# Second attention: the last tile's output ahead of the FFN keys, and the norm weight folded into the output weight

**Profiler page.** One profiled execution on the slowest core, in us unless ns is written; L12 is line 12 of the kernel. 1 busy time (PEld: TensorE's weight loads), 2 busy tenths in 40 slices (PEclk: granted clock), 3 DMA queues, 4 the chain that ended last, 5 costly groups with the idle time before them and its releaser, 6 DMA issues. The chain is left out here.

```text
span 963.3 us, 24400 instructions; the slowest of 8 cores (952.5 to 963.3 us)
## 1 busy us (share of the span) xinstructions
PE 825.8 (86%) x9472; PEld 585.0 (61%) x9472; DVE 775.7 (81%) x1584; ACT 610.0 (63%) x1105; POOL 475.7 (49%) x746
## 2 busy tenths in 40 slices
PE   1678889879888853799999899989999999899984
PEld 0324666646666632466677677767776777677763
DVE  7998889335888765789989998898889988988852
ACT  1574878766554401667777677767786777677750
POOL 7045344123222135776566566557655656556610
PEclk9999999999999985999999999999999999999995
DMA  6500000000000030323115212522251334221300
GB/s 185 163 1 1 3 3 3 3 1 1 1 1 1 1 110 0 88 54 81 45 45 174 70 45 73 153 64 59 75 155 48 82 92 118 68 61 45 80 11 17
DMA packets 38216, 54.91 MB, mean 57 GB/s; under 512 B 7632, under 2 KB 20430, under 8 KB 37326
## 3 DMA queue, kind: packets, MB, share of 16 engines
q1 hardware_dynamic: 31334, 42.79, 16.6%
q10 hardware_dynamic: 6760, 10.48, 3.3%
HBM read 21.45 MB, written 0.33 MB: 23 GB/s over the span
## 5 line engine op out<-in xcount | busy, mean ns | idle before, releaser
L1863 PE MATMUL PR<-Wqkv,XA 128*128 128x512 f32 x360 | 180.2, 610 | 9.7 <-ACT sqb L1675 7.7
L862 DVE TENSOR_REDUCE mxh<-pS 128x1 f32<-128x512 f32 x160 | 98.5, 680 | 10.7 <-PE pS L660 10.4
L1570 POOL TENSOR_TENSOR qc<-qc,t2q 128x512 f32<-128x512 f32 x60 | 75.2, 1274 | 51.9 <-DVE t2q L2135 51.8
L567 ACT ACTIVATE PT<-pE 128x512 f32<-128x512 f32 x160 | 82.9, 609 | 18.4 <-PE pE L673 18.2
L1863 PEld LDWEIGHTS PR<-Wqkv,XA 128*128 128x128 f32 x360 | 58.8, 190 | 52.8 <-issue 33.3
L1589 POOL TENSOR_TENSOR tn<-rr 128x33 f32<-128x33 f32 (+2 forms) x33 | 7.8, 238 | 151.9 <-DVE rr L138 151.9
L1570 POOL TENSOR_TENSOR kc<-kc,t2k 128x512 f32<-128x512 f32 x60 | 75.1, 1274 | 0.0
L1705 ACT ACTIVATE kT<-PS 64x512 f32<-64x512 f32 x120 | 70.7, 589 | 7.0 <-PE PS L1879 6.2
L1711 ACT ACTIVATE oT<-PR 128x512 f32<-128x512 f32 x60 | 35.9, 599 | 46.0 <-PE PR L1879 46.0
L1907 PE MATMUL PS<-kT,qT 128*32 128x128 f32 x1920 | 64.9, 276 | 0.0
L1938 PE MATMUL PO<-V,TP 128*32 128x128 f32 x1920 | 64.8, 276 | 0.0
(11 more groups left out here) (292 smaller groups left out, 2232.0 us busy)
## 6 DMA issues: line engine op xcount, KB each, us to landing
V<-V SPq DMA_DIRECT2D x180, 128.0 KB, 2.4
V<-V SPq DMA_DIRECT2D x120, 64.0 KB, 2.0
Wqkv<-in_L_ffn_Wqkv ACTq DMA_DIRECT2D x4, 1536.0 KB, 6.7
Wqkv<-in_L_ffn_Wqkv SPq DMA_DIRECT2D x2, 1536.0 KB, 7.9
Wo<-in_L_ffn_Wo ACTq DMA_DIRECT2D x4, 512.0 KB, 8.1
W<-in_L_ffn_W ACTq DMA_DIRECT2D x4, 341.0 KB
Wo<-in_L_ffn_Wo SPq DMA_DIRECT2D x2, 512.0 KB, 10.5
W<-in_L_ffn_W SPq DMA_DIRECT2D x2, 341.0 KB
```

The costliest lines, as they stand in the source:

```text
L567: act.activation(PT[:, (n * HEADS + h) % RING, 4 * part:4 * part + 4], pE[:, e % BANKS], ACT.Exp, scale=SCALE0).then_inc(s["exp_done"], 1)
L862: dve.tensor_reduce(mxh[:, h, a:a + 1], pS[:, j % BANKS, :], AX_X, ALU.max).then_inc(s["max_done"], 1)
L1570: ins = pool.tensor_tensor(dst, dst, halves(t2[:])[:, :, e, :], ALU.add)
L1863: pe.matmul(PR[:, h, :], tile(XA, n), Wqkv[:, l % 2, c:c + 512], start=True, stop=True)\
```

**Starting point.**

| | us |
|---|---|
| median of 3 runs | 965.55 |
| lowest, highest | 965.09, 1043.92 |
| profiled execution, its time | 965.16 |
| its span, slowest core (core 0) | 963.3 |
| spans of cores 0, 2, 4, 6 (first tiles) | 963.3, 959.4, 961.8, 962.1 |
| spans of cores 1, 3, 5, 7 (last tiles) | 959.8, 955.3, 952.5, 956.1 |

**Task.**

```python
def _L1_attn_ref(x, Wq, Wk, Wv, Wf, Wb, A_log, dt_bias, Wg, bg, Wo, norm_w):
    ...
    _, o = jax.lax.scan(step, state0, (qs, kss, vs, gs, bs))
    o = jnp.moveaxis(o, 0, 1)
    o = o * jax.lax.rsqrt(jnp.mean(o * o, axis=-1, keepdims=True) + RMS_EPS) * norm_w
    gate = jax.nn.sigmoid(x @ Wg + bg).reshape(b, s, h, d)
    o = (o * gate).reshape(b, s, h * d)
    return o @ Wo

def attn_layer(x, Wqkv, qs, ksc, Wo):
    b, n, _ = x.shape
    qkv = x @ Wqkv
    q, k, v = jnp.split(qkv, 3, -1)
    ...
    q = l2norm(q) * qs
    k = l2norm(k) * ksc
    ...
    q = q * cos * scale + rotate_half(q) * sin * scale
    inv = 1.0 / scale
    k = k * cos * inv + rotate_half(k) * sin * inv
    out = local_attention(q, k, v)
    out = out.transpose(0, 2, 1, 3).reshape(b, n, INNER)
    return out @ Wo
```

**Modification.** It splits `opening` into parts. VectorE does the tables first, then `o1`, then the rotation of the queries, then the rest of the output chain, then the rotation of the keys, `add_y`, and at the end the norms, the root guesses and the clearing of `kT`. TensorE transposes the output between the query and key projections; ScalarE squares `o1` ahead of the queries. GpSimd multiplies `wo` by the norm weight once, before the second attention's work, in place of one product for each tile; the weight is loaded as a column by two DMAs.

```diff
-ATTN1_IN = 16 * 17
+ATTN1_IN = 16 * 18
...
-    load(keep["nw"][:], io["L1_attn_norm_w"].partition_broadcast(P))
+    for half in range(2):
+        load(keep["nw"][half * D1:half * D1 + D1, :], io["L1_attn_norm_w"].rearrange("(d o) -> d o", o=1))
...
         def l1_pool(pool, plan):
             def follow(plan):
                 none, outs, _ = counts(plan)
+                pool.wait_ge(w_in, ATTN1_IN)
+                pool.tensor_scalar(wo[:], wo[:], nw[:, 0:1], None, ALU.mult).then_inc(s["wo_scaled"], 1)
...
-                    pool.wait_ge(s["g_kept"], 2 * m + 2)
-                    gs = twoG[:, m % 2]
-                    pool.tensor_tensor(heads(gs), heads(gs), nw[:].unsqueeze(1).broadcast_to([P, HEADS, D1]),
-                                       ALU.mult).then_inc(s["gw_ready"], 1)
...
@@ l1_act
-                    if m + 1 == outs:
-                        opening()
                     act.wait_ge(s["o1_ready"], m + 1)
                     act.activation(sqo[:], o1[:], ACT.Square).then_inc(s["sqo"], 1)
                     if m + 1 < outs:
                         gates(m + 1)
+                opening("q")
                 keep_turned(outs - 1, oT, PA, "o_turned", "oT_kept")
+                opening("k")
@@ l1_pe
-                def out(c):
+                def out(m, c):
+                    if m == 0 and c == 0:
+                        pe.wait_ge(s["wo_scaled"], 1)
...
                 pe.wait_ge(s["g_kept"], 2 * outs)
-                opening()
+                opening("q")
                 turn_o(outs - 1)
+                opening("k")
                 pe.wait_ge(s["oT_kept"], outs)
                 for c in range(NCH):
-                    out(c)
+                    out(outs - 1, c)
@@ l1_dve
                     else:
-                        opening()
+                        opening("tables")
                     dve.wait_ge(s["o_ready"], m + 1)
                     dve.tensor_tensor(o1[:], PA[:].rearrange("p a n -> p (a n)"), fs[:], ALU.mult).then_inc(s["o1_ready"], 1)
                     if m > 0:
                         add_y(m - 1)
                     if ahead:
                         add_increment(m)
+                    else:
+                        opening("q")
 
                     dve.wait_ge(s["o1_ready"], m + 1)
-                    dve.wait_ge(s["gw_ready"], m + 1)
+                    dve.wait_ge(s["g_kept"], 2 * m + 2)
...
+                opening("k")
                 add_y(outs - 1)
+                opening("roots")
...
@@ ffn_pool
-                pool.wait_ge(l1["gw_ready"], len(plan.outs))
+                pool.wait_ge(l1["gq_ready"], len(plan.outs))
@@ ffn_pe (ffn_act is split into "q" and "k" in the same way)
+                def opening(x):
+                    for h in ((1, 0) if plan.first else (0, 1)):
+                        if x == "q":
+                            pe.wait_ge(l0["xa_set"], 2 * OWN)
+                            project_q(0, h)
+                        else:
+                            project_k(0, h)
@@ ffn_dve
                 def tables_k(n):
                     if n == 0 or steps[n - 1][0] < steps[n][0]:
                         tables(n, "k", D1)
-                    if n == 0:
-                        dve.memset(kT[0:D1, 1], 0.0).then_inc(s["zeroed_too"], 1)
...
+                def opening(x):
+                    order = (1, 0) if plan.first else (0, 1)
+                    if x == "tables":
+                        dve.wait_ge(l1["g_ready"], 2 * len(plan.outs))
                         tables_q(0)
-                        rotate_q(0, 1)
-                        rotate_q(0, 0)
+                        tables_k(0)
+                    if x == "q":
+                        for h in order:
+                            rotate_q(0, h)
+                    if x == "k":
+                        for h in order:
+                            rotate_k(0, h)
+                    if x == "roots":
                         norm_q(0)
-                        tables_k(0)
-                        rotate_k(0, 1)
-                        rotate_k(0, 0)
                         norm_k(0)
                         roots_floor(0)
                         roots_guess(0)
...
+                        dve.memset(kT[0:D1, 1], 0.0).then_inc(s["zeroed_too"], 1)
```

More of the change, by code:

```diff
@@ L971, in l1_attn_phase @@
                  "b_kept", "f_kept", "g_kept", "sqq", "sqk", "r_ready", "q_turned", "k_turned", "qT_kept",
-                 "kT_kept", "qd_ready", "vp_ready", "kp_ready", "gq_ready", "gw_ready", "s_ready", "w_ready",
+                 "kT_kept", "qd_ready", "vp_ready", "kp_ready", "gq_ready", "wo_scaled", "s_ready", "w_ready",
                  "o_ready", "st_ready", "st_kept", "o1_ready", "sqo", "o2_ready", "o_turned", "oT_kept",
@@ L1286, in follow @@
                         if m > 0:
-                            out(c)
+                            out(m - 1, c)
                         if ahead and c % 4 == 1:
@@ L1815, in second_part @@
                         take_p(n + 1, 1)
[L1817 to L1827, removed]
+                def opening(x):
+                    for h in (1, 0):
+                        if x == "q":
+                            square_q(0, h)
+                        else:
+                            square_k(0, h)
                 def layers():
@@ L2326, in second_part, with opening @@
                         divide(n + 1, 1)
-                def opening():
-                    dve.wait_ge(l1["g_ready"], 2 * len(plan.outs))
-                    if plan.first:
+                def opening(x):
+                    order = (1, 0) if plan.first else (0, 1)
+                    if x == "tables":
+                        dve.wait_ge(l1["g_ready"], 2 * len(plan.outs))
                         tables_q(0)
-                        rotate_q(0, 1)
-                        rotate_q(0, 0)
+                        tables_k(0)
+                    if x == "q":
+                        for h in order:
[4 more added lines that the diff above has]
+                    if x == "roots":
                         norm_q(0)
-                        tables_k(0)
-                        rotate_k(0, 1)
-                        rotate_k(0, 0)
                         norm_k(0)
@@ L2424, in build @@
             "alog": sb("alog", [P, HEADS]), "alogF": sb("alogF", [P, NCH]),
-            "nw": sb("nw", [P, D1]), "dist": sb("dist", [P, P]), "before": sb("before", [P, P]),
+            "nw": sb("nw", [P, 1]), "dist": sb("dist", [P, P]), "before": sb("before", [P, P]),
             "trow": sb("trow", [P, P]), "rev": sb("rev", [P, OWN]),
```

**Forecast.** One chain on core 0, from the last tile's output to the layers, not throughput, was taken as the bound; 7 us there plus up to 2 us in earlier tiles, taken as 8 us in all, gave 957.5 us, range 951.5 to 962.5.

**Effect.** The kernel now needs 1.6% less time.

The ratio of after to before is 0.9838, with a 95% interval from 0.9801 to 0.9875. The two runs of after that it rests on took 951.34 and 948.51 us, so the change saves about 15.6 us. In two further runs, of 972.67 and 1015.20 us, cores of one half of the chip had a lower granted clock, and they are not compared. The profiled run took 951.34 us; its slowest core is core 2 (949.5 us), and core 0, whose rows of before are shown above, went from 963.3 to 944.6 us.

The account below looks back on a forecast made before the run.

Parts of the forecast that it names:

- the first-tile cores end last: Whole run: the even cores, which have the first tiles, end last, so core 0 decides the time.
- one chain bounds the hand-over: From second attention to layers: nothing bound by throughput, one chain from the last tile's output; residual kept 19 us earlier.
- the chain was forecast at 17 us: Last tile's products to residual: 19.8 us from o1 before, plus 2.6 for query rotation, less about 5 for slow operations.
- The rotation of the queries: In the chain from o1 to the residual: the new order adds this work, about 2.6 us.
- The slow 16-column operations: VectorE, o1 to residual: about 5 us saved, as GpSimd is mostly idle there; one had taken 1.84 us.
- delay GpSimd's refining: Behind the residual: norms and root guesses take some 3 us, so refining begins at about 366 us, no longer 362.7.
- The forecast 7 us: Hand-over on core 0: gain left once GpSimd, free at about 387 us with VectorE ahead, sets the pace.
- clearing half of `kT` behind the roots: Strongest way to a slower end: holds back GpSimd's refining and scaling, layers start rhythm 4 us later than before, 969.5 us.
- the one product with `wo` is off the path: GpSimd: one product with wo is added, off the path.
- the odd cores gain a little more: At the hand-over: the odd cores should gain a little more than core 0's 7 us.
- up to 2 us in the earlier tiles: Earlier tiles: norm-weight products GpSimd no longer does may free VectorE of up to 2 us.

Follow-up runs that it names:

- the fold alone: Kernel before with the norm weight multiplied once into the output weight, the opening's old order kept; 958.9 us median, ratio 0.9937.

**Why the prediction was wrong: the tile loop, priced at one microsecond, gave ten.**

**The main cause of the gain.** On the cores with the first tiles, taking the product by the norm weight off GpSimd shortened the tile periods of the second attention: the three from one output to the next from 26.9 or 27.7 us to 24.85 us, and the fourth, up to the end of the last tile's products, from 24.7 to 21.5 us on core 0. Alone it took 10.4 us off the mean span of these cores, which set the time before. The new order alone took 5.8 us off them, and 11.8 us off the others.

**How it works.** While GpSimd multiplied 128x1024 numbers, both sources in SBUF, a 16-column operation of VectorE took 2.26 us instead of 0.18: it ended when GpSimd's did. That operation stands in the output chain for which TensorE's transposes wait, so the loop of VectorE and TensorE was 2.05 us longer (26.90 against 24.85 us on a core at full clock). A spare product in the same place, which nobody waits for, brought back 1.59 us per tile, exactly what the held operation grew by; the same product some 8 us later in the tile cost the period nothing. The Trainium skill, "SBUF — State Buffer", section "SBUF: two separate sides", says that VectorE and GpSimd share a pair of SBUF ports as an exclusive lock held for the whole instruction, which a VectorE operation with two sources in SBUF needs while a GpSimd instruction reads SBUF. The operation here has two sources in SBUF, and the trace agrees, with 0.03 us between the two ends in the run with the spare product.

**A second effect on some cores.** With the product in place, TensorE waited 2.04 us in each tile before the transposes, and on those cores with 27.7 us per tile it then ran its score products at 0.42 us instead of 0.27, which cost 0.8 us more. The granted clock of such a tile was 0.93, so part of it ran at the lower of the two levels, 1.2 GHz, and the rest at 2.4 GHz; without the wait it was 1.00. Core 2 before had the same wait (2.01 us), kept 0.27 us and had 26.9 us per tile, so the slower clock does not always follow the wait; what decides was not found. The Trainium skill, "TensorE: Matmul & The Clock Gate", section "Part 1: The HAM clock gate (the "warmup" mystery)", ties the clock to how busy TensorE has been; the rows of core 0 agree, and those of core 2 do not show why it kept the full clock.

**The other steps.**
- That the first-tile cores end last, and that no engine's throughput but one chain bounds the hand-over: held.
- From the last tile's products to the residual kept, the chain was forecast at 17 us: it is 18.8 us, against 19.8 from `o1` to the residual before. The rotation of the queries cost 2.7 us (2.6 forecast). The slow 16-column operations gave 4.3 us and not 5: one still takes 1.19 us, beside GpSimd's sums. And the key projections came in between: the copy of the turned output was ready 2.2 us before they ended, but the output product behind them took 2.31 us where it had taken 3.76, so 0.6 us were lost. Before, on core 0:

```profile
378.20 3.76 PE L1192 MATMUL PD<-wo,oT 128*128 128x128 f32 x16 [1.11 <-ACT oT L1033]
```

- That the norms and root guesses, moved behind the residual, delay GpSimd's refining and that GpSimd then sets the pace: held. From the products' end to the second refining 41.2 us were forecast (387 less 345.8), and 41.55 us were measured on core 0, without a wait for VectorE, against 48.35 us before. The forecast 7 us are there (6.8), in part by luck: the first refining began 21.65 us after the products and not 20.2, and it then went 0.9 us faster than before.
- That clearing half of `kT` behind the roots could hold back GpSimd and the first scores: did not happen. From the first refining to the scaled keys GpSimd took 9.8 us, less than the 10.7 before, and the first scores came 38.8 us behind the products' end, against 48.3.
- That the one product with `wo` is off the path: held on the even cores. On the odd ones it cost 1.6 us (from the last input copy to the first output 49.3 us against 47.7, with the fold alone), which did not set the time of the kernel after.
- That the odd cores gain a little more: not so, both kinds gained 15.6 us.

**The step that failed.** The prediction allowed "up to 2 us in the earlier tiles" in all, and put 1 us of it into the sum, for the products that GpSimd no longer does. The mechanism was in its hands: it used a 1.84 us operation of VectorE beside a busy GpSimd to shorten the last tile's chain. But the same pattern is in every tile (2.26 us at L153, in the fourth 2.28 us at L152), the held operation lies on the loop, and there are four periods: 4 x 2.05 = 8.2 us, and up to 11.4 us on cores that also lost the clock. With that term the sum would have been 965.5 - 7 less 8.2 to 11.4, or 947 to 950 us, against 949.9 measured. That it comes so close is partly luck, for some 3 us were given back later.

**What was given back.** At the second refining the even cores are 17.7 us ahead (mean 375.4 against 393.1 us), at the end 14.8 us in the profiled runs (mean span 946.9 against 961.65). The loss of 2.9 us lies in two places, and both show TensorE's lower clock.

The first is the step behind the second refining. From there to the third refining the even cores take 17.7 to 17.8 us, against 16.1 before. TensorE now waits for GpSimd's scaled queries, and the projections behind that wait run slowly. Core 0 after, then before:

```profile
380.38 0.66 PE L1880 MATMUL PS<-ident,qc 128*128 128x128 f32 x4 [3.39 <-POOL qc L1609]
380.88 3.32 PE L1864 MATMUL PR<-Wqkv,XA 128*128 128x512 f32 x4
```

```profile
400.00 1.88 PE L1863 MATMUL PR<-Wqkv,XA 128*128 128x512 f32 x4
```

The granted clock between the two refinings was 0.90 after and 1.00 before.

The second place is the end, where the work thins out. Core 2 after, then core 0 before (stretch, busy us, granted clock, DMA share and GB/s at the end of the line):

```profile
924.00:949.00 25.00, 11.98 (x49) 9.07 (x48) 6.37 (x24) 2.21 (x7) 1.94 (x10) 0.50 0.06 17
```

```profile
942.00:963.00 21.00, 8.84 (x38) 6.47 (x36) 4.68 (x16) 1.33 (x4) 1.16 (x6) 0.50 0.07 20
```

How long the half clock lasts there differs from core to core, and the time from the third refining to the end goes with it (the half clock is added up from the granted clock of the last 60 us):

| core | half clock, us: before, after | third refining to the end, us: before, after |
|---|---|---|
| 0 | 21.7, 17.3 | 553.0, 551.8 |
| 2 | 17.2, 27.6 | 551.5, 554.8 |
| 4 | 21.2, 22.0 | 552.6, 553.0 |
| 6 | 21.3, 27.9 | 552.6, 555.1 |

In the mean 3.3 us more of half clock go with 1.3 us more time. That the clock is the cause is read from this agreement; no run changed it alone. Core 2 ends 4.9 us behind core 0 after, and 3.0 us of that arise here. Why the half clock begins at different moments was not found.

**What to carry to other kernels.**

When an elementwise product on GpSimd can be dropped or moved, look in the rows for VectorE's small operations that take 1 to 2 us instead of 0.2 beside it, ask whether they lie on the loop that sets the period, and multiply by the number of periods. If they do, moving the product to where VectorE soon waits for others is as good for the period as dropping it (24.85 us per tile in both cases here). One such operation is left in the kernel after: the 16-column operation at L1415 takes 1.10 us in the middle tiles, beside GpSimd's product `fs`, where it took 0.22 us in the last tile before. And where cores have different shares of work, sum a change for each kind of core by itself, by its mean span, and take the slower kind: its two parts, 9.9 and 5.8 us, add up to the 15.6 us of both, while the times of the runs, 6 and 4 us, do not.

**What had not been expected of the hardware.**

- GpSimd's clearings did not hold VectorE as its products did: on core 0 before, the clearing of `V` (0.95 us from 339.73) ran beside VectorE's two table products, which took 0.48 us each. A table product of the same size took 1.54 us (from 351.39) beside GpSimd's sums of two sources.
- A wait of TensorE of 2 us in each tile was followed by score products at 0.42 instead of 0.27 us on some cores and not on others, in the same run.
